# Reciprocals of the softmax denominators to all partitions: over DRAM in place of TensorE products

## What was changed

VectorE no longer splits the reciprocals into two parts; it turns them in 32x32 blocks, so that a tile's 128 values lie along rows of 32. SyncE stores them to DRAM in four small transfers, waits until they have landed, and loads them to all 128 partitions with one broadcast transfer. TensorE's products and ScalarE's copy go, and with them the wait of `turn` for that copy. The load of the third group's queries moves ahead of the context load, and the clearing of `token_rows` moves from SyncE's queue to GpSimd's.

```diff
         E, raw = sb("E", [128, BUFS, KW]), sb("raw", [128, BUFS, RAW_W])
         mx, negm = sb("mx", [128, TILES_B, 3]), sb("negm", [128, TILES_B])
         sc_now = sb("sc_now", [128, TILES_B])
-        den, rden = sb("den", [128, TILES_B, 3]), sb("rden", [128, TILES_B])
-        rden_hi, rden_lo = sb("rden_hi", [128, TILES_B], F32R), sb("rden_lo", [128, TILES_B], F32R)
+        den = sb("den", [128, TILES_B, 3])
+        rden_now, rden_T = sb("rden_now", [128, 32]), sb("rden_T", [128, 32])
         OT = xnT[:].rearrange("p c b q -> p (c b q)")
         S_ps = [ps(f"S{i}") for i in range(3)]
         T_ps = [ps(f"T{i}") for i in range(3)]
...
                     if b > 0 or g >= 2:
                         sp.wait_ge(q_split, 4 * b + g - 1)
                     sp.dma_start(q_raw[:, g % 2, 0:w], qd[nb, :, lo:lo + w]).then_inc(q_in[g % 2], 16)
+
+                def spread(b, g):
+
+                    n, w, half = len(COLS[g]), GROUP_W[g], g % 2
+                    sp.wait_ge(rden_s, RD * (4 * b + g + 1))
+                    if b > 0 or g >= 2:
+                        sp.wait_ge(o_taken, 4 * b + g - 1)
+                    for i in range(4):
+                        sp.dma_start(rden_d[half].rearrange("(k i r) -> k i r", i=4, r=32)[0:n, i, :],
+                                     rden_T[32 * i:32 * i + n, :]).then_inc(rden_out, 16)
+                    sp.wait_ge(rden_out, 64 * (4 * b + g + 1))
+                    sp.dma_start(rden_b[:, half, 0:w], rden_d[half, 0:w].partition_broadcast(128)).then_inc(rden_in[half], 16)
                 if following:
                     following.load(sp)
...
                         ahead.load_mask(sp, mask_in[nb])
                     load_q(b, nb, 0)
                     load_q(b, nb, 1)
+                    if b > 0:
+                        spread(b - 1, 3)
+                    load_q(b, nb, 2)
+                    spread(b, 0)
                     sp.wait_ge(ctxN_split, 3 * (b + 1))
                     ahead.load_N(sp, ctxN_in[nb])
-                    load_q(b, nb, 2)
                     load_q(b, nb, 3)
-                    if following:
-                        following.clear(sp, b, NB - 1)
+                    spread(b, 1)
+                    spread(b, 2)
+                spread(NB - 2, 3)
                 if load_shared:
                     sp.wait_ge(ctxT_split, 3 * NB)
                     sp.wait_ge(ctxN_split, 3 * NB)
                     load_shared(sp)
+                for g in range(4):
+                    spread(NB - 1, g)
                 if following:
                     following.wait(sp)
+                for i in range(2):
+                    sp.wait_ge(rden_in[i], 32 * NB)
                 sp.wait_ge(ctxT_loaded, 16 * NB)
                 sp.wait_ge(ctxN_loaded, 64 * NB)
                 for i in range(2):
...
                 pool.memset(den[:], 1.0).then_inc(zeroed, 1)
                 if following:
                     following.zeros(pool)
+                    for b in range(NB - 1):
+                        pool.wait_ge(scores_taken, SLOTS_B * b + 1)
+                        following.clear(pool, b, NB - 1)
                 if routing:
                     routing.constants(pool)
                 for s in spent:
...
                     pe.wait_ge(exp_done, SLOTS_B * b + i + 1)
                     if b > 0 or i >= 3:
                         pe.wait_ge(elo_s, SLOTS_B * b + i - 2)
-                    if c == 0:
-                        for g in range(4):
-                            if t == (GROUP_LAST[g] + PRODUCT - 2) % TILES_B and (b > 0 or g < 3):
-                                pe.wait_ge(rden_in, 4 * (b if g < 3 else b - 1) + g + 1)
                     if c == 2 and routing:
                         for rb, s in routing.steps_at(routing.PE_AT, TILES_B * b + t + 2):
                             routing.used(pe, rb, s)
...
                         ins = pe.transpose(T_ps[c][0:w, 128 * j:128 * j + rows], E[0:rows, buffer_of(b, t), lo:lo + w],
                                            ident[0:rows, 0:rows])
                     ins.then_inc(turned, 1)
-
-                def spread_rden(b, g):
-
-                    pe.wait_ge(rden_split, 4 * b + g + 1)
-                    pe.wait_ge(elo_s, SLOTS_B * b + 3 * GROUP_LAST[g] + 1)
-                    for i in range(len(COLS[g])):
-                        rows, kk = min(128, GROUP_W[g] - 128 * i), GROUP_LO[g] // 128 + i
-                        out = T_ps[0][:, 128 * i:128 * i + rows]
-                        pe.matmul(out, rden_hi[0:rows, kk:kk + 1].to_broadcast([rows, 128]), identR[0:rows, 0:rows],
-                                  start=True, stop=False)
-                        ins = pe.matmul(out, rden_lo[0:rows, kk:kk + 1].to_broadcast([rows, 128]), identR[0:rows, 0:rows],
-                                        start=False, stop=True)
-                    ins.then_inc(spread, 1)
                 def context_product(b, g, j):
                     if j == 0 and (b > 0 or g > 0):
...
                 def rest(b, u):
                     for g in range(4):
                         i = u - (GROUP_LAST[g] + PRODUCT)
-                        if i == 0:
-                            spread_rden(b, g)
                         if 0 <= i < NT:
                             for j in range(TB * i, TB * (i + 1)):
                                 context_product(b, g, j)
...
                     n = len(COLS[g])
                     ks = slice(GROUP_LO[g] // 128, GROUP_LO[g] // 128 + n)
                     dve.wait_ge(exp_done, SLOTS_B * b + 3 * GROUP_LAST[g] + 3)
-                    dve.tensor_reduce(rden[:, ks], den[:, ks, :], AX_X, ALU.add).then_inc(rden_s, 1)
+                    now = rden_now[:, 0:n]
+                    if b > 0 or g > 0:
+                        dve.wait_ge(rden_s, RD * (4 * b + g))
+                    dve.tensor_reduce(now, den[:, ks, :], AX_X, ALU.add).then_inc(rden_s, 1)
                     dve.wait_ge(rden_s, RD * (4 * b + g) + 1)
-                    dve.reciprocal(rden[:, ks], rden[:, ks]).then_inc(rden_s, 1)
+                    dve.reciprocal(now, now).then_inc(rden_s, 1)
                     if not rms:
                         dve.wait_ge(side_made, 4 * (b + 1))
                         dve.wait_ge(rden_s, RD * (4 * b + g) + 2)
-                        dve.tensor_scalar(rden[:, ks], rden[:, ks], seen[:, b % 2:b % 2 + 1], None, ALU.mult)\
+                        dve.tensor_scalar(now, now, seen[:, b % 2:b % 2 + 1], None, ALU.mult)\
                            .then_inc(rden_s, 1)
                     dve.wait_ge(rden_s, RD * (4 * b + g + 1) - 1)
-                    dve.tensor_copy(rden_hi[:, ks], rden[:, ks]).then_inc(rden_s, 1)
-                    dve.wait_ge(rden_s, RD * (4 * b + g + 1))
-                    dve.tensor_tensor(rden_lo[:, ks], rden[:, ks], rden_hi[:, ks], ALU.subtract).then_inc(rden_split, 1)
+                    if b > 0 or g > 0:
+                        dve.wait_ge(rden_out, 64 * (4 * b + g))
+                    dve.transpose(rden_T[:], rden_now[:]).then_inc(rden_s, 1)
                 def take_o(b, g):
                     lo, w = GROUP_LO[g], GROUP_W[g]
                     dve.wait_ge(pv_thirds, NT * (4 * b + g + 1))
-                    dve.wait_ge(rden_in, 4 * b + g + 1)
+                    dve.wait_ge(rden_in[g % 2], 16 * (2 * b + g // 2 + 1))
                     if g == 0 and b > 0:
                         dve.wait_ge(y_ready, b)
                     dve.tensor_tensor(OT[:, lo:lo + w], O_ps[:, 0:w], rden_b[:, g % 2, 0:w], ALU.mult).then_inc(o_taken, 1)
...
                     dve.wait_ge(y_added, NB)
+                dve.memset(rden_now[:], 1.0)
                 dve.memset(T_ps[2][:, 128 * (TB - 1):], 0.0).then_inc(zeroed, 1)
                 if rms:
                     take_scales(0, None)
...
                                    T_ps[c][:, :].rearrange("p (j q) -> p j q", j=TB)[:, :, 0:rows],
                                    ACT.Copy).then_inc(ehi_s, 1)
-                def take_rden(b, g):
-                    act.wait_ge(spread, 4 * b + g + 1)
-                    if b > 0 or g >= 2:
-                        act.wait_ge(o_taken, 4 * b + g - 1)
-                    act.activation(rden_b[:, g % 2, 0:GROUP_W[g]], T_ps[0][:, 0:GROUP_W[g]], ACT.Copy).then_inc(rden_in, 1)
-
                 def route(turn):
                     if routing:
                         for rb, s in routing.steps_at(routing.ACT_AT, turn):
...
                             exps(b, 3 * (u - 1) + c)
                 def rest(b, u):
-                    for g in range(4):
-                        if u == GROUP_LAST[g] + PRODUCT:
-                            take_rden(b, g)
                     if 2 <= u < TILES_B + 2:
                         for c in range(3):
                             e_high(b, 3 * (u - 2) + c)
...
     def zeros(self, pool):
         pool.memset(self.zero[:], 0.0).then_inc(self.zeroed, 1)
-    def clear(self, sp, part, parts):
```

(20 more changed lines are left out.)

## The computation

```python
scores = jnp.einsum('bhtd,bhsd->bhts', q, k) / scale
mask = vision_mask[:, None, None, :]
scores = jnp.where(mask, scores, -jnp.inf)
attn = jax.nn.softmax(scores, axis=-1)
attn = jnp.nan_to_num(attn, nan=0.0)
out = jnp.einsum('bhts,bhsd->bhtd', attn, v)
```

## The kernel as it stood

| | before |
|---|---|
| median of 3 runs | 2099.21 us (2098.1 to 2100.48) |
| the profiled execution: time, span | 2095.86 us, 2094.1 us |
| PE busy | 1977.0 us (94%) |
| DVE busy | 1525.0 us (73%) |
| ACT busy | 1309.4 us (63%) |
| mean DMA | 145 GB/s |

### Profiler output for the unedited kernel

One profiled execution on the slowest core, in us unless ns is written; L12 is line 12 of the kernel. 1 busy time (PEld: TensorE's weight loads), 2 busy tenths in 40 slices (PEclk: granted clock), 3 DMA queues, 4 the chain that ended last, 5 costly groups with the idle time before them and its releaser, 6 DMA issues. The chain is left out here.

```text
span 2094.1 us, 36268 instructions
## 1 busy us (share of the span) xinstructions
PE 1977.0 (94%) x10882; PEld 1691.5 (81%) x10882; DVE 1525.0 (73%) x4585; ACT 1309.4 (63%) x3164; POOL 473.3 (23%) x767
## 2 busy tenths in 40 slices
PE   6899999999999899999698999999999998999992
PEld 5899899899889677888577988888898895677762
DVE  4587887887887498877547888888888874555555
ACT  3676776777777487888347777777777772222220
POOL 0000000000000277776102113223223222233331
PEclk9999999999999999999899999999999998999996
DMA  4454144144230310010417455465465331899995
GB/s 170 170 210 184 45 191 184 54 182 184 66 151 1 122 52 23 24 57 4 137 49 197 142 160 155 141 169 154 143 163 163 114 105 44 256 317 324 309 291 177
DMA packets 131635, 302.89 MB, mean 145 GB/s; under 512 B 19466, under 2 KB 77194, under 8 KB 122634
## 3 DMA queue, kind: packets, MB, share of 16 engines
q1 hardware_dynamic: 105626, 208.67, 30.1%
q0 software_dynamic: 25840, 92.15, 15.6%
HBM read 208.77 MB, written 91.97 MB: 144 GB/s over the span
## 5 line engine op out<-in xcount | busy, mean ns | idle before, releaser
L883 DVE TENSOR_TENSOR l_e_lo<-l_T,l_e_hi 128x512 fp32r<-128x512 f32 (+3 forms) x624 | 369.2, 619 | 207.9 <-ACT l_e_hi L1019 207.7
L1019 ACT ACTIVATE l_e_hi<-l_T 128x512 fp32r<-128x512 f32 (+1 forms) x624 | 317.5, 582 | 301.5 <-PE l_T L710 301.4
L710 PE MATMUL l_T<-ident,l_E 128*128 128x128 f32 (+1 forms) x2496 | 300.3, 269 | 6.1 <-DVE l_e_lo L883 5.5
L1011 ACT ACTIVATE l_E<-l_E,l_negm 128x512 f32<-128x512 f32 (+1 forms) x416 | 298.2, 729 | 10.7 <-DVE l_negm L867 10.6
L710 PEld LDWEIGHTS l_T<-ident,l_E 128*128 128x128 f32 (+1 forms) x2496 | 274.0, 140 | 23.0 <-issue 12.8
L690 PE MATMUL l_S<-l_ctxT_hi,l_q_hi 128*128 128x512 f32 (+3 forms) x624 | 267.8, 429 | 7.2 <-DVE l_mx L861 4.5
L737 PE MATMUL l_O<-l_e_hi,l_ctxN_hi 128*128 128x384 f32 (+1 forms) x704 | 249.9, 355 | 2.1 <-DVE xnT L910 1.3
L739 PE MATMUL l_O<-l_e_hi,l_ctxN_lo 128*128 128x384 f32 (+1 forms) x704 | 242.7, 345 | 0.0
L738 PE MATMUL l_O<-l_e_lo,l_ctxN_hi 128*128 128x384 f32 (+1 forms) x704 | 242.2, 344 | 0.0
L1611 ACT ACTIVATE s_sq<-s_ps 128x512 f32<-128x512 f32 (+1 forms) x364 | 215.5, 598 | 41.6 <-PE s_ps L1524 16.4
L691 PE MATMUL l_S<-l_ctxT_lo,l_q_hi 128*128 128x512 f32 (+3 forms) x624 | 237.8, 381 | 0.0
(11 more groups left out here) (298 smaller groups left out, 4200.4 us busy)
## 6 DMA issues: line engine op xcount, KB each, us to landing
token_rows<-zero SPq DMA_DIRECT2D x56, 1024.0 KB
ex_wgu<-in_wgu SPq DMA_DIRECT2D x101, 352.0 KB, 5.1
ex_wd<-in_wd SPq DMA_DIRECT2D x101, 192.0 KB, 6.8
l_side<-r_rows POOLq DMA_DIRECT2D x32, 564.1 KB, 4.3
ex_rows<-token_rows SPq DMA_DIRECT2D x101, 128.5 KB
l_ctxT_raw<-in_ctxT SPq DMA_DIRECT2D x16, 722.0 KB, 6.8
l_ctxN_raw<-in_ctxN SPq DMA_DIRECT2D x16, 704.0 KB
l_q_raw<-q_rows SPq DMA_DIRECT2D x42, 192.0 KB, 3.9
```

What stands on the lines that cost most here:

```text
L710: ins = pe.transpose(T_ps[c][0:w, 128 * j:128 * j + rows], E[0:rows, buffer_of(b, t), lo:lo + w], ident[0:rows, 0:rows])
L883: dve.tensor_tensor(e_lo[:, TB * c:TB * c + n, at:at + rows], T_ps[c][:, 0:128 * n].rearrange("p (j q) -> p j q", j=n)[:, :, 0:rows], e_hi ...
L1011: act.activation(E[0:rows, buffer_of(b, t), lo:lo + w], said, ACT.Exp, bias=negm[0:rows, t:t + 1], accum_out=den[0:rows, kk, c:c + 1]).the ...
L1019: act.activation(e_hi[:, TB * c:TB * (c + 1), at:at + rows], T_ps[c][:, :].rearrange("p (j q) -> p j q", j=TB)[:, :, 0:rows], ACT.Copy).th ...
```

## A guess before measuring

TensorE was taken to set the pace in both attention phases. From 2099.2 us, 48.5 for the removed products was subtracted and 3 added for short last-batch steps and the shared weights' load: 2054 us, range 2044 to 2078.

## Timing with the edit

Faster: a run takes 0.74% less time than it did.

The changed kernel takes 2085.53 us (median of 6 runs, 2080.61 to 2090.98) and the kernel before, run beside it, 2099.45 us (6 runs, 2098.1 to 2104.4). The ratio is 0.9926, 95% interval 0.991 to 0.9941: faster by 0.7%, 14 us, where 45 us were forecast.

A forecast was written before the change was run, and what follows sets the result against it.

The forecast's parts named there:

- TensorE sets the pace, and what leaves its queue leaves the time: Both attention phases: TensorE busy 646 of 660 and 599 of 605 us, so removing 208 pairs of products saves 48.5 us.
- priced at 0.70 us: Group of three pairs ahead of its context product: first pair 564.74, context product 565.44, so 0.233 us a pair.
- Nothing was allowed for the clearing of `token_rows` on GpSimd's queue: Clearing moved to GpSimd's queue: claimed to cost nothing, as GpSimd is nearly idle there.
- The chain of transfers hides: Four stores, a wait, one broadcast load between reciprocals and `take_o`: 8 to 13 us, within 17 to 19 us free.
- The strongest way to the other side: Clearing's 56 transfers of 1 MB stretch chains to 22 us; first layer's 32 groups stall 3 us each: 2150 us; slower 0.10.
- 3 us had been allowed: Last batch of each layer: short steps, and in the second layer the shared weights' load ahead of four chains; 3 us together.

## Review

### Why the prediction was wrong

The forecast was 2054 us, 45 us less; the kernel takes 2085.5, 14 us less. The direction was right, the size three times too large.

- **TensorE sets the pace, and what leaves its queue leaves the time: this is the step that failed.** A group's six products were priced at 0.70 us, from the distance between the first of them and the context product that follows, with the words "without them it would have stood at 564.74". It would not. The context product writes the one PSUM tile of `O` and waits until VectorE has emptied it of the group before; in the kernel before that multiplication ended at 565.39 us and the product started at 565.44. The products filled a wait that was there anyhow. TensorE was busy without setting the pace at that place. This is the main cause of the shortfall: three groups in four of each batch, priced together at 33.6 us for the two layers, gave some 8 us. The steps that hold them fell by 0.06 to 0.09 us in the first layer (7.37 to 7.28 us and so on) and by 0.16, 0.29 and 0.35 in the second, and TensorE's waits for the multiplication rose from 6 to 39. Two runs show it. Putting equal products back in these groups brought only 9 us of their 33.5 us into the attention phases, of which 3.6 lie in the steps of the usual batches; the gain of the second layer's first two groups stayed, so it comes of other parts of the change (VectorE's shorter work or ScalarE's copy, not told apart). And emptying `O` earlier, which brings nothing clear of noise to the kernel with the products (2096.6 us to 2097.5), took the changed kernel from 2085.5 to 2064.9 us.
- **What was gained** comes in the main from the fourth group, whose predecessor is emptied a step earlier: its step fell from 8.17 to 6.88 us and from 8.10 to 6.80 us, 1.3 us in each of 14 batches (seven a layer, whose fourth group runs beside the next batch), 18 us. It had been priced at 0.93 us a batch, 15 us for 16. At one such place its products had begun late, 0.53 us behind the last score product, because VectorE's low parts were late, and taken 1.12 us; the context product stood 1.65 us behind the last score product and now stands 0.36 behind it. The fourth group of the last batch runs at the end of the layer, and in the first layer that end (from the last tile's first score product to the last `take_o`) stayed at 23.2 us.
- **Nothing was allowed for the clearing of `token_rows` on GpSimd's queue.** This was the term mis-sized second. The argument was that GpSimd is nearly idle; but the cost lies in the DMA engines that it loads. On GpSimd's queue the first 8 MB were issued within 4.4 us at the very start of the phase, beside the first loads, and the query load that the second batch needs landed 21.8 us after its issue, where it had been 8.7; on SyncE's queue the clearing had started behind these loads, at 107 us. The first batch took 80.8 us in place of 68.6. With the first part of the clearing started half a batch later the batch took 67.3 us, and the kernel 2076.2 (the gain of the whole kernel is less sure than the batch's: 9.3 us by the medians, 3.6 by the ratios). The section "Queues, rings and completion order" of the Trainium skill's page DMA: Bandwidth & Descriptors says that each DMA engine takes packets in turn from the queue rows that have work for it; the trace agrees in that the load on another queue was slowed by the clearing and not held back until its end (it landed at 101.69 us, the last of the eight pieces at 109.68).
- **The chain of transfers hides: right, but barely in places.** From the turning on VectorE to the landing it took 5.3 us in the middle in the first layer and 9.6 in the second, where 8 to 13 had been estimated and 17 to 19 were free. The strongest way to the other side, a chain of 22 us in all the first layer's groups beside the clearing, did not come: there only the fourth group's chains run fully beside the clearing, six of them took 16.8 to 18.1 us, and they were there 0.1 to 1.3 us before `take_o` began. In the second layer one chain took 23.4 us, in the last batch, behind the load of the shared weights, and 3 us had been allowed. TensorE waited 3.4 us for it, its granted clock then stood at 0.50, its lower level, from 1680 to 1685 us, and the step took 5.3 us longer than before the change. The end of that layer gave most of it back: from the last tile's first score product to the last `take_o` it took 24.0 us in place of 28.4. In the kernel before, TensorE had worked 3.3 and 4.0 us of two stretches of 5 us there and its clock then stood at 0.51 (1735 to 1740 us); in the changed kernel it stood at 1.00 throughout that end. The forecast had no term for this, and why the one fell and the other did not is open.

The sum closes: 18.1 us from the fourth groups, 7.8 from the others and 4.4 at the end of the second layer, less 12.2 in the first batch and 5.3 in the one long step, are 12.8 us, and the two attention phases together got shorter by 12.8 us. The other 2.5 us of the 15.3 between the two profiled spans lie outside: 1.5 us ahead of the first phase and 2.5 between the two, less 1.5 behind the second; they were not looked into.

### What to carry to other kernels

Before an instruction is priced by the start of the one behind it, look what else that next one waits for, and when that came: here the multiplication that it waited for ended 0.05 us ahead of it, on another engine, in the same window of the timeline. An engine that is busy for 98% can still be paced by a buffer that another engine empties, if its work happens to fill the wait; a cheap way to find out is to put equal idle work back, or to move the emptying. And bulk traffic that moves to an idle queue still shares the DMA engines: look at what is loaded for the next stage at the time when it starts.

### What the runs showed that was not expected

- GpSimd's queue took eight issues of 1 MB in 4.4 us (77.96 to about 82.4 us), and the engines were full from 85 to 105 us, at 421 to 422 GB/s. On SyncE's queue eight issues had started between 107.31 and 114.66 us, the later ones 1.25 us apart. The engines were as full there (419 GB/s from 115 to 125 us), so what made the stall is when the clearing ran, beside a load that the next batch needed, and not how dense it was.
- In the stall the granted clock of TensorE fell to 0.50 of full speed, its lower level of 1.2 GHz, in the stretch from 95 to 105 us, after a stretch in which it had worked 1.85 us of 10. The section "What's actually happening" of the Trainium skill's page TensorE: Matmul & The Clock Gate says that the throttled state is the default and activity lifts it, and the trace agrees with that. In the stretch behind the stall the clock was 0.77 in the mean, so the stall cost a little more than its wait.
- A turning of 128x32 on VectorE took 0.21 us. The four small stores and the broadcast through DRAM, issues and both landings together, came to 5.0 us at the least.
